# Turning the mixing matrices on VectorE and GpSimd in place of TensorE and ScalarE

## What was changed

The repeated weights are masked to a width of 32 channels only (`near_heads`: the four heads of one block of 32), VectorE turns each 32 x 32 block (`turn_near`), and GpSimd repeats the result over the four blocks and masks it by block (`spread`). The task `mix_T` is gone from TensorE's and ScalarE's lists, and the mask table is narrower.

```diff
-T_FQ, T_FK, T_G, T_ID, T_MASK, T_ROLL = 0, 128, 256, 320, 448, 576
+NEAR = 32 // DH
+QUADS = 128 // 32
+T_FQ, T_FK, T_G, T_ID, T_NEAR, T_BLOCK, T_ROLL = 0, 128, 256, 320, 448, 452, 456
...
 # GpSimd
-            def mix(c):
+            def near_heads(c):
                 pool.wait_ge(s_roll, c.number + 1)
                 if c.has(2):
-                    pool.wait_ge(s_mixT_ps, c.number - 1)
-                pool.tensor_tensor(mix_s[:, c.slot].rearrange("p b (h d) -> p b h d", d=DH),
-                                   roll_w[:, :, :].unsqueeze(2).broadcast_to([128, NB, HEADS, DH]),
-                                   head_mask.rearrange("p (h d) -> p h d", d=DH).unsqueeze(1).broadcast_to([128, NB, HEADS, DH]),
-                                   ALU.mult).then_inc(s_mix, 1)
+                    pool.wait_ge(s_nearT, c.number - 1)
+                pool.tensor_tensor(near_s[:, c.slot].rearrange("p b (h d) -> p b h d", d=DH),
+                                   roll_w[:, :, :].unsqueeze(2).broadcast_to([128, NB, NEAR, DH]),
+                                   near.unsqueeze(1).unsqueeze(3).broadcast_to([128, NB, NEAR, DH]),
+                                   ALU.mult).then_inc(s_near, 1)
+            def spread(c):
+                wait_apart(pool, s_nearT, c.number + 1)
+                if c.has(2):
+                    wait_apart(pool, s_mixed_ps, c.number - 1)
+                pool.tensor_tensor(mixT[:, c.slot].rearrange("p b (q n) -> p b q n", n=32),
+                                   nearT_s[:, c.slot].unsqueeze(2).broadcast_to([128, NB, QUADS, 32]),
+                                   quad.unsqueeze(1).unsqueeze(3).broadcast_to([128, NB, QUADS, 32]),
+                                   ALU.mult).then_inc(s_mixT, 1)
...
-                for task, lag in ((hit, 3), (hit_pairs, 3), (roll_sum, 3), (mix, 3), (variance2, 4), (root2, 4),
-                                  (norm2, 4), (variance1, 0), (root1, 0), (round_x, 4), (quant_x, 4), (norm1, 0),
+                for task, lag in ((hit, 3), (hit_pairs, 3), (roll_sum, 3), (near_heads, 3), (variance2, 4), (root2, 4),
+                                  (norm2, 4), (spread, 3), (variance1, 0), (root1, 0), (round_x, 4), (quant_x, 4), (norm1, 0),
                                   (prob, 2)):
 # VectorE
+            def turn_near(c):
+                dve.wait_ge(s_near, c.number + 1)
+                if c.has(2):
+                    dve.wait_ge(s_mixT, c.number - 1)
+                vec.transpose(nearT_s[:, c.slot].rearrange("p b n -> p (b n)"),
+                              near_s[:, c.slot].rearrange("p b n -> p (b n)")).then_inc(s_nearT, 1)
...
-                for task, lag in ((stats2, 4), (moments2, 4), (stats1, 0), (conv_left_4, 5),
+                for task, lag in ((stats2, 4), (moments2, 4), (stats1, 0), (conv_left_4, 5), (turn_near, 3),
                                   (moments1, 0), (conv_left_5, 5), (largest, 2), (conv_right_5, 5), (drop, 2),
 # ScalarE: mix_T is taken out of the list
-            def mix_T(c):
-                act.wait_ge(s_mixT_ps, c.number + 1)
-                sc.copy(mixT[:, c.slot], bank3[:, :].rearrange("p (b n) -> p b n", b=NB)).then_inc(s_mixT, 1)
 # TensorE: mix_T is taken out of the list
-            def mix_T(c):
-                pe.wait_ge(s_mix, c.number + 1)
+            def mixed(c):
+                pe.wait_ge(s_mixT, c.number + 1)
                 if c.has(1):
                     pe.wait_ge(s_x2, c.number)
-                for b in range(NB):
-                    last = tr(bank3[:, b * 128:(b + 1) * 128], mix_s[:, c.slot, b], ident)
-                last.then_inc(s_mixT_ps, 1)
```

More of the change, by code:

```diff
@@ L89, in tables @@
     t[:, T_ID:T_ID + 128] = np.eye(128)
-    t[:, T_MASK:T_MASK + 128] = c[:, None] // DH == c[None, :] // DH
+    t[:, T_NEAR:T_NEAR + NEAR] = c[:, None] // DH % NEAR == np.arange(NEAR)[None, :]
+    t[:, T_BLOCK:T_BLOCK + QUADS] = c[:, None] // 32 == np.arange(QUADS)[None, :]
     t[:, T_ROLL:T_ROLL + DH] = (c[:, None] % DH - np.arange(DH)[None, :]) % DH
@@ L151, in build @@
         inv_dft, ident = tab[:, T_G:T_G + L], tab[:, T_ID:T_ID + 128]
-        head_mask, roll = tab[:, T_MASK:T_MASK + 128], tab[:, T_ROLL:T_ROLL + DH]
+        near, quad = tab[:, T_NEAR:T_NEAR + NEAR], tab[:, T_BLOCK:T_BLOCK + QUADS]
+        roll = tab[:, T_ROLL:T_ROLL + DH]
         wq_s, wk_s, wv_s, wo_s = (sb(n, [128, 128]) for n in ("wq_s", "wk_s", "wv_s", "wo_s"))
@@ L192, in build @@
         roll_w = sb("roll_w", [128, NB, DH])
-        mix_s = sb("mix_s", [128, 2, NB, 128])
+        near_s, nearT_s = sb("near_s", [128, 2, NB, 32]), sb("nearT_s", [128, 2, NB, 32])
         mixT = sb("mixT", [128, 2, NB, 128])
@@ L232, in build @@
              "s_drop", "s_same", "s_tanh"))
-        (s_below, s_inv_below, s_grow, s_total, s_inv_total, s_prob, s_hit, s_hit2, s_roll, s_mix,
-         s_mixT_ps, s_mixT, s_mixed_ps, s_mixed, s_attn, s_x2, s_st2, s_mv2, s_var2, s_rstd2, s_xn2, s_am1,
+        (s_below, s_inv_below, s_grow, s_total, s_inv_total, s_prob, s_hit, s_hit2, s_roll, s_near,
+         s_nearT, s_mixT, s_mixed_ps, s_mixed, s_attn, s_x2, s_st2, s_mv2, s_var2, s_rstd2, s_xn2, s_am1,
          s_unit1, s_scale1, s_xr, s_xq, s_xqT_ps, s_xqT) = (sem(n) for n in (
              "s_below", "s_inv_below", "s_grow", "s_total", "s_inv_total", "s_prob", "s_hit", "s_hit2",
-             "s_roll", "s_mix", "s_mixT_ps", "s_mixT", "s_mixed_ps", "s_mixed", "s_attn", "s_x2", "s_st2",
+             "s_roll", "s_near", "s_nearT", "s_mixT", "s_mixed_ps", "s_mixed", "s_attn", "s_x2", "s_st2",
              "s_mv2", "s_var2", "s_rstd2", "s_xn2", "s_am1", "s_unit1", "s_scale1", "s_xr", "s_xq",
@@ L758, in step @@
                 for task, lag in ((round_h, 6), (v, 2), (middle_tap_4, 5), (xc, 1), (middle_tap_5, 5), (hq_T, 6),
-                                  (q_k, 1), (silu_product, 5), (tanh_drop, 2), (silu, 5), (mix_T, 3), (q_spectrum, 1),
+                                  (q_k, 1), (silu_product, 5), (tanh_drop, 2), (silu, 5), (q_spectrum, 1),
                                   (mixed, 3), (xq_T, 4)):
@@ L840, in corr @@
                 last.then_inc(s_corr, 1)
-            def mix_T(c):
-                pe.wait_ge(s_mix, c.number + 1)
+            def mixed(c):
+                pe.wait_ge(s_mixT, c.number + 1)
                 if c.has(1):
                     pe.wait_ge(s_x2, c.number)
-                for b in range(NB):
-                    last = tr(bank3[:, b * 128:(b + 1) * 128], mix_s[:, c.slot, b], ident)
-                last.then_inc(s_mixT_ps, 1)
-            def mixed(c):
-                pe.wait_ge(s_mixT, c.number + 1)
                 for b in range(NB):
@@ L928, in step @@
             def step(at):
-                for task, lag in ((xc_T, 1), (hidden_5, 5), (corr, 2), (hq_T, 6), (q_and_k, 1), (mix_T, 3), (output, 6),
+                for task, lag in ((xc_T, 1), (hidden_5, 5), (corr, 2), (hq_T, 6), (q_and_k, 1), (output, 6),
                                   (dft, 1), (h_T, 5), (mixed, 3), (xq_T, 4), (values, 1), (project, 3), (hidden_4, 4),
```

## What the kernel has to compute

```python
Q = (queries @ wq).reshape(Bv, Lv, H, Dh).transpose(0, 2, 3, 1)   # H = 16, Dh = 8
...
corr = irfft(rfft(Q, axis=-1) * conj(rfft(K, axis=-1)), n=Lv, axis=-1)
top_vals, top_idx = jax.lax.top_k(corr, 4)
w = softmax(top_vals, axis=-1)
for i in range(4):
    gather_idx = (t[None, None, :] - top_idx[..., i]) % Dh
    rolled = take_along_axis(V, gather_idx[..., None], axis=2)
    out = out + w[..., i, None] * rolled
...
x = x + out @ wo
# then x + bit_linear(silu(conv(bit_linear(layernorm(x), w1))), w2)
```

## The kernel as it stood

| | before |
|---|---|
| median of 3 runs | 218.83 us (216.96 to 219.36) |
| the profiled execution | 217.58 us, span 215.8 us |
| TensorE matmul busy | 183.3 us (85%), 1484 instructions |
| VectorE busy | 167.5 us (78%), 754 instructions |
| ScalarE busy | 134.8 us (62%), 258 instructions |
| GpSimd busy | 131.1 us (61%), 312 instructions |
| chain that ended last | PE 46%, DVE 21%, issue 10%, POOL 9%, ACT 8% |
| `mix` on GpSimd (L394), 16 times | 20.3 us, mean 1271 ns |
| copy of `mixT` on ScalarE (L696), 16 times | median 584 ns |

### One profiled run, no edit

How to read it: one execution, slowest core, us unless ns; L and a number is a source line. 1 busy time by engine, 2 the same in 40 slices (tenths; PEclk the granted TensorE clock), 3 DMA queues, 4 the chain that set the end, 5 groups by cost and what they waited for, 6 DMA issues and landing times.

```text
span 215.8 us, 5313 instructions
## 1 busy us (share of the span) xinstructions
PE 183.3 (85%) x1484; PEld 156.1 (72%) x1484; DVE 167.5 (78%) x754; ACT 134.8 (62%) x258; POOL 131.1 (61%) x312
## 2 busy tenths in 40 slices
PE   0588795969999999999999999999999968659632
PEld 0467684858888888888888888888888946546431
DVE  1658686478989898989899989998979898673531
ACT  0322443376868777777777787868686767573631
POOL 4133779837777778677868787778784647332000
PEclk9999999799999999999999999999999999995875
DMA  5702110200030303030303031303111020101010
GB/s 179 194 0 73 53 58 16 73 27 2 14 112 24 102 23 99 26 102 24 97 24 97 24 97 29 93 28 93 32 41 49 28 74 2 52 0 49 0 49 24
DMA packets 22177, 11.78 MB, mean 55 GB/s; under 512 B 2448, under 2 KB 21904, under 8 KB 22160
## 3 DMA queue, kind: packets, MB, share of 16 engines
q1 hardware_dynamic: 22160, 11.59, 18.5%
HBM read 7.39 MB, written 2.10 MB: 44 GB/s over the span
## 4 chain that ended last, share of the span: by engine, by line
PE 46%; DVE 21%; issue 10%; POOL 9%; ACT 8%; DMA 3%; DVEq 1%; SPq 0%; POOLq 0%; ACTq 0%
PE bank L883 7%; PE bank L898 7%; PE bank L812 5%; PE bank L838 4%; PE bank L909 3%; DVE am L631 3%; DVE y L611 3%; PE bank L800 3%; PE bank L822 3%; PE bank L866 2%; DVE res L650 2%; PE bank L925 2%; DVE y L604 2%; DVE top_i L506 2%; PE bank L875 2%
## 5 line engine op out<-in xcount | busy, mean ns | idle before, releaser
L604 DVE SCALAR_TENSOR_TENSOR y<-bank,taps,y 128x252 f32<-128x252 f32 x48 | 21.3, 475 | 11.9 <-ACT y L714 11.5
L749 ACT ACTIVATE hr<-bank,round_s,scale_s 128x512 f32<-128x512 f32 x32 | 23.2, 773 | 9.6 <-DVE scale_s L640 9.5
L714 ACT ACTIVATE y<-bank,conv_bias,taps 128x256 f32<-128x256 f32 x48 | 25.6, 574 | 4.5 <-PE bank L898 2.3
L883 PE MATMUL bank<-xqT,w1T 128*128 128x256 f32 x96 | 27.8, 401 | 0.5 <-ACT xqT L704 0.5
L334 POOL TENSOR_TENSOR rstd<-var,neg_half 128x2 f32<-128x2 f32 x32 | 22.8, 712 | 2.7
L898 PE MATMUL bank<-xqT,w1T_tap 128*128 128x256 f32 x96 | 24.2, 389 | 0.0
L909 PE MATMUL bank<-tab,h 128*128 128x128 f32 x128 | 18.2, 287 | 6.7 <-ACT h L736 4.9
L631 DVE TENSOR_REDUCE am<-bank 128x2 f32<-128x1024 f32 x16 | 19.4, 1214 | 4.4 <-PE bank L909 4.4
L909 PEld LDWEIGHTS bank<-tab,h 128*128 128x128 f32 x128 | 14.4, 146 | 11.4 <-ACT h L736 11.4
L402 POOL TENSOR_SCALAR xr<-xn,scale_s 128x128 f32<-128x128 f32 x32 | 11.6, 370 | 17.7 <-DVE scale_s L594 17.7
L755 ACT ACTIVATE hqT<-bank 128x1024 bf16<-128x1024 f16 x16 | 16.4, 1022 | 9.1 <-PE bank L917 9.1
(11 more groups left out here) (95 smaller groups left out, 459.7 us busy)
## 6 DMA issues: line engine op xcount, KB each, us to landing
x_in<-in_x SPq DMA_DIRECT2D x16, 128.0 KB, 2.3
ctx_in<-in_ctx SPq DMA_DIRECT2D x16, 128.0 KB, 2.3
x_res<-in_x SPq DMA_DIRECT2D x16, 128.0 KB, 2.4
x_late<-x SPq DMA_DIRECT2D x16, 128.0 KB, 2.1
result<-res SPq DMA_DIRECT2D x16, 128.0 KB, 1.9
w_in<-in_L_ffn_w SPq DMA_DIRECT2D x2, 256.0 KB, 3.7
tab<-in_table SPq DMA_DIRECT2D x1, 292.0 KB, 3.2
wq_s<-in_L_xattn_wq SPq DMA_DIRECT2D x1, 64.0 KB, 3.3
```

What stands on the lines that cost most here:

```text
L604: last = vec.scalar_tensor_tensor(y_v[:, :, 1:L], hid[:, :, 0:L - 1], taps[:, j, 0:1], y_v[:, :, 1:L], ALU.mult, ALU.add)
L714: last = sc.activation(y[:, c.slot, j], hid_tile(j), ACT.Identity, bias=conv_bias[:, j:j + 1], scale=taps[:, j, 1:2])
L749: last = sc.activation(hr[:, c.slot, t], bank67[:, t], ACT.Identity, bias=round_s[:, 0:1], scale=scale2_s[:, c.slot, t:t + 1])
L883: last = mm(hid_tile(j), w1T[:, j], xqT[:, c.slot, :, 1:L + 1], start=True, stop=True)
```

## Timing with the edit

Run time went up by 3.0%.

The changed kernel takes 224.49 us (median of 4 runs, 223.53 to 225.47) against 217.9 us (216.44 to 219.36), a ratio of 1.0297 with a 95% interval of 1.0248 to 1.0347: 6.6 us slower.

What follows compares the result with a forecast made beforehand. The prediction took VectorE, with ScalarE's middle taps, as the bounding loop. About 13 full steps each paying 0.24 us for the turn added 3.1 us, with nothing given back: 221.9 us, range 218.3 to 224.5.

Steps and rivals of the forecast that it cites:

- VectorE is the loop that sets the step: In full operation VectorE, with ScalarE's middle taps between its scale and left taps, sets the step of about 10.7 us.
- what is taken from TensorE and ScalarE comes back as waiting: TensorE's four transposes (about 0.44 us of queue) and ScalarE's 0.58 us copy lie outside the loop; TensorE waits longer for h.
- the turn, the new transpose on VectorE: Between VectorE's left taps and moments, 128 elements per partition: 0.19 to 0.27 us, estimate 0.24, about 13 steps, 3.1 us.
- GpSimd's later expansion is nearly absorbed: GpSimd's added quarter-size product and later expansion nearly fit into its 7.7 us wait in ten steps for VectorE's scale.
- TensorE's order is the real limit: Rival: TensorE's 0.44 us comes out of part of the steps, ending at 215.5 us; faster by over 1% had 0.11.

## Looking back

### Why the forecast of slower was right, and its sum was not

The main cause of the measured loss is the new place of GpSimd's large product. This product, the expansion of the turned weights over the four blocks (1.04 us), runs just when VectorE comes to `drop_s`, a subtraction of 16 elements with both inputs in SBUF, and VectorE is held until GpSimd's instruction has ended. `drop_s` grew from 0.24 to 0.74 us on average in each of eight steps of full operation, and the step from 10.69 to 11.19 us: 4.0 us in the profiled executions, against a loss of 6.6 us between the medians. With the expansion moved by one GpSimd task and nothing else changed the kernel took 220.91 in place of 224.49 us, and the step was 10.60 us.

- That VectorE is the loop that sets the step, and that what is taken from TensorE and ScalarE comes back as waiting: right. The 0.50 us that VectorE lost showed one for one in the step. TensorE's wait ahead of the transposes of h grew from 3.4 to 8.4 us in ten steps. Part of that is the longer step: with the expansion moved, so that the step was short again, it was 5.8 us in eleven, and with four unused transposes put back on TensorE in the changed kernel still 7.9 us.
- That the turn, the new transpose on VectorE, costs it 0.24 us in 13 steps, 3.1 us: this step of the forecast failed, and it was the whole sum. Its duration was sized well (0.302 us, between the 0.277 and 0.363 us of the nearest rows), but it is not paid. The turn alone, added to the kernel before, gave a ratio of 1.0017 (0.998 to 1.0054) and the same step of 10.69 us; with the turn left out of the changed kernel, the step stayed at 11.14 us. In the kernel before, the third left tap, which comes behind the place of the turn, starts 0.03 us after the end of a middle tap of ScalarE; the engine looked full there, but it was waiting for that tap, and the turn fell into the wait. The rows of VectorE that the forecast leaned on did not show it; ScalarE's line of the same moment does (0.57 us from 118.29, so until 118.86, and the tap starts at 118.89).
- That GpSimd's later expansion is nearly absorbed, since GpSimd waits for VectorE's scale: GpSimd's own order did absorb it (that wait is still 6.6 us in nine steps). What was not asked is which VectorE instruction it would then lie beside, and that term, 0.50 us in each of eight steps, stood at nothing in the sum.
- That TensorE's order is the real limit and the kernel ends at 215.5 us: not borne out. With four unused transposes put back on TensorE the kernel took 223.89 us, not more than the 224.49 us without them.

The time (224.49 us, at the upper edge of 218.3 to 224.5) thus came out by another mechanism than forecast: that slower was right, and that the time fell just inside the range, is luck. The rest of the loss, 2.7 us by the medians, is not settled. It lies ahead of and behind the eight steps. In the profiled executions the part ahead of them took 0.88 us longer, for which no cause is shown, and the part behind them 2.97 us longer, with TensorE's mean granted clock at 0.80 there against 0.87. The length of that last part goes with the clock and not with the edit: it took 59.3 to 60.0 us at 0.87 or 0.88 in the kernel before, with the turn alone added to it, with the turn left out of the changed kernel, and with the expansion moved and TensorE's transposes put back; it took 61.9 to 62.6 us at 0.80 to 0.82 in the changed kernel, with the expansion moved alone, and with the transposes put back alone. The whole runs point the same way. Those of the changed kernel had mean clocks of 0.935 to 0.944, those of the kernel before 0.950 to 0.958; the latter took 218.95 to 219.61 us at 0.950 and 216.64 to 218.47 us at 0.957 or 0.958. Why TensorE was granted less in so many runs of the changed kernel is open: with the turn left out it does as little as there, and two of four runs still had 0.957 or 0.958; with its full work put back in the changed kernel only one of four had.

The Trainium skill, "SBUF — State Buffer", section "Who interferes with whom", has the rule for the main cause: a VectorE instruction with two inputs in SBUF and a GpSimd instruction that reads SBUF need the same read port. In "SBUF: two separate sides" it adds that whoever starts first keeps it for the whole instruction. The traces agree for the expansion: `drop_s` ended 0.03 us behind it whether it started 0.36 us into it (0.71 us long) or together with it (1.07 us long), and took 0.16 or 0.17 us where it was over before the expansion began. They do not agree for every GpSimd instruction with inputs in SBUF: in one step while the pipeline of the changed kernel filled, `drop_s` started at 45.65, 0.16 us into GpSimd's power of two elements (`rstd`, 0.71 us from 45.49), and took 0.17 us. Here the measurement decides: that power did not hold it.

### What to carry to other kernels

When work moves between engines, ask not only how long it takes there but beside which instructions it will run: line up the new place of a long GpSimd instruction with VectorE's order, and keep it off instructions that read two SBUF tensors. A VectorE instruction whose mean duration has grown although nobody touched it, and that ends with a GpSimd instruction, is the mark of this; moving the GpSimd task by one place can undo it. Instructions without idle time between them do not prove that an engine is full: look at what the next one was released by.

### What the runs showed of the hardware

A VectorE instruction with one input can be held too. While the pipeline fills, the expansion of the changed kernel (to 34.59 us) lies beside other work:

```profile
33.55 1.04 POOL L408 TENSOR_TENSOR mixT<-nearT_s,tab 128x512 f32<-128x512 f32 x1
33.62 0.42 DVE L602 TENSOR_REDUCE am<-xn 128x2 f32<-128x256 f32 x1 [1.01 <-POOL xn L346]
34.07 0.54 DVE L606 TENSOR_SCALAR unit_s<-am 128x2 f32<-128x2 f32 x1
```

The scaling of two elements takes 0.54 us instead of the 0.16 us it takes in the full steps, and ends at 34.61, while the reduction of 256 elements beside the same expansion takes 0.42 us, against 0.40 us there. With the turn left out, and with the transposes put back, the same scaling beside the same expansion took 0.54 us too. And GpSimd's products of equal size differ by their operands: 128x512 elements took 1.27 us as `mix` and 1.04 us as the expansion, 128x128 elements 0.46 us as `hit_s` and 0.40 us as `near_heads`; why they differ is not shown.
